# A layer's output projection: weights loaded a stage earlier, code written out, four buffers, no copies of the tile

## The chip, the cores and the metric

One core of a Trainium2 chip (trn2). The metric is the time of one execution on the device, in microseconds (us). Everything is float32 where this document speaks of it.

## What is computed

Two layers over 4096 tokens of width 256. Each layer is a mixer or an attention, a residual sum with a layer norm, and a mixture of experts with another residual sum and layer norm. The change is in the second layer, between its attention and its experts:

```python
x = _layernorm(x + _L1_attn_ref(x, Wq, bq, Wk, bk, Wv, bv, Wo, bo), axis=-1)
x = _layernorm(x + _L1_ffn_ref(x, Wr, br, W1, b1, g1, be1, W2, b2), axis=-1)

def _L1_attn_ref(x, Wq, bq, Wk, bk, Wv, bv, Wo, bo):
    ...
    out = jnp.einsum('bhts,bhsd->bhtd', att, V)
    out = out.transpose(0, 2, 1, 3).reshape(Bsz, t_len, d)
    return out @ Wo.T + bo

def _L1_ffn_ref(x, Wr, br, W1, b1, g1, be1, W2, b2):
    x_flat = x.reshape(-1, x.shape[-1])
    logits = (x_flat @ Wr + br) / max(ROUTER_TEMP, 1e-06)
    ...
```

The stage attend_out computes the last line of the attention (out @ Wo.T + bo), the residual sum, the layer norm (without scale and shift) and the product x @ Wr for the routing.

## The kernel before

The kernel is one sequence of stages, each a block in which the five engines run their own programs, with semaphores between them; a stage begins when the one before has ended on all engines. In order: mixer, mixer_out, dispatch0, experts0, combine0, attend, attend_out, dispatch1, experts1, combine1. The stage before the change is attend (the attention itself, L1675), the one behind it dispatch1, which starts with DMAs at L2643.

attend_out (L2070) goes over 32 tiles of 128 tokens by 256. A tile takes these steps:

- ScalarE copies the attention's tile o into ao_oc (L2185).
- TensorE transposes ao_oc in two halves into ao_pT (L2149); ScalarE moves that to ao_oT (L2191).
- TensorE multiplies ao_oT with the weights ao_w into ao_pO (L2156), four instructions.
- GpSimd adds the bias to the residual tile, ao_xb (L2131), and VectorE adds ao_pO and ao_xb to ao_res (L2222).
- VectorE takes statistics (L2224), aggregates them (L2226) and adds epsilon, ao_var (L2227). It waits for its own result after the first two. GpSimd raises ao_var to -0.5, ao_rs (L2126).
- VectorE normalizes ao_res into ao_xo (L2235). SyncE stores ao_xo in DRAM (L2111), ScalarE copies it to the resident tile x3, which is x in the profile (L2198).
- TensorE transposes ao_xo into ao_pX (L2163), ScalarE moves it to ao_xT (L2196), TensorE multiplies it with the router's weights into ao_pG (L2170), ScalarE moves the logits out (L2204).

The steps of different tiles are skewed: step s of a program does the first part of tile s, the next part of tile s-1 and so on. The helper steps (L433) writes out the first and the last few steps and runs those between in a loop whose body has two steps; addresses and the numbers that semaphores are compared with are computed in registers there. On TensorE a step does ao_pT of tile s-1, ao_pO of s-2, ao_pX of s-4 and ao_pG of s-5. On VectorE it does ao_res to ao_var of tile s-2 and then ao_xo of tile s-3. Every buffer exists twice. So ao_res of a tile waits for xo_done of the tile two back (L2221), and ao_xo waits for the store, the transpose and the copy of the tile two back (L2232 to L2234).

SyncE first loads ao_w (256 KB) and ao_bias (128 KB, broadcast to all partitions), and waits for both. GpSimd and TensorE wait for both, too. Then, per tile, SyncE issues one block of 256 KB of the experts' weights W1 and W2 into the large tile R (L2108), waits for ao_xo and stores it.

w13s and w2s are two resident tiles, of the same sizes as ao_w and ao_bias. They hold the weights of the first layer's shared expert, and are read last by TensorE in combine0, the stage ahead of attend. In attend, SyncE's program (L1767) loads three tables, waits for far_done from GpSimd's copies, stores and reloads the far part, and loads the residual rows x2.

## Time and profile before

| | us |
|---|---|
| three runs | 1419.38, 1415.66, 1420.30 |
| their median | 1419.38 |
| the profiled execution, its own time | 1413.6 |
| its span, from first to last instruction | 1411.4 |
| attend_out, first DMA issue to the next stage's | 1001.6 to 1080.1 |

Busy over the whole span: TensorE 81%, its weight loads 52%, VectorE 65%, ScalarE 40%, GpSimd 41%. A profile row gives times from the start of the span. PE is TensorE's matmuls, PEld its weight loads, DVE VectorE, ACT ScalarE, POOL GpSimd, SP SyncE; a q behind a name is the engine's queue. PEclk is the granted clock of TensorE in parts of full speed. A matmul's end is modelled, so starts are firmer than ends.

### The profile page before, as it was taken

How to read it: one execution, taken by the hardware profiler on the slowest of the kernel's cores; microseconds unless marked ns; L12 is line 12 of the kernel's file. 1: busy time of each engine (PE TensorE's matmuls, PEld its weight loads, DVE VectorE, ACT ScalarE, POOL GpSimd, SP SyncE). 2: the span in 40 equal slices, each digit the busy share in tenths (PEclk: the TensorE clock that was granted, in tenths of full speed). 3: DMA queues.
4: the chain of work that ended last, by engine and by line, in shares of the span. 5: the costliest groups of instructions: out<-in, count | busy, mean ns of one | idle time of the engine just before them, and what ended most of it. 6: DMA issues, size and time to landing. Idle time of an engine off the chain costs nothing. (4 is left out here: it accounts for less than half of the span.)

```text
span 1411.4 us, 22751 instructions
## 1 busy us (share of the span) xinstructions
PE 1138.7 (81%) x4693; PEld 737.6 (52%) x4693; DVE 917.2 (65%) x2778; ACT 562.8 (40%) x1388; POOL 574.4 (41%) x581
## 2 busy tenths in 40 slices
PE   7999947977699999996689988949494489999910
PEld 3434316964478887773334434423373267777710
DVE  4667655738744444443788986848677777777737
ACT  3554536513645554542022220001363346555623
POOL 0000011101065555535777609109262147777622
PEclk9999977978699999998888999979797589999965
DMA  5000021129055555556344404040265123333363
GB/s 197 1 0 0 0 75 62 47 74 305 9 159 163 159 159 157 154 131 235 107 138 120 131 30 71 13 123 0 75 182 175 21 72 108 106 105 101 93 233 150
DMA packets 111128, 149.65 MB, mean 106 GB/s; under 512 B 37328, under 2 KB 90928, under 8 KB 110144
## 3 DMA queue, kind: packets, MB, share of 16 engines
q1 hardware_dynamic: 90306, 90.13, 19.7%
q0 software_dynamic: 20736, 58.49, 15.3%
q8 instruction: 41, 0.67, 0.2%
q14 instruction: 45, 0.36, 0.1%
HBM read 100.49 MB, written 48.08 MB: 105 GB/s over the span
## 5 line engine op out<-in xcount | busy, mean ns | idle before, releaser
L761 POOL DMA_INDIRECT e_xg<-x_d,slot_tok x144 | 136.3, 947 | 133.3 <-DVE e_wcol L859 96.3
L798 PE MATMUL e_pH<-R,e_xT 128*128 x576 | 153.6, 390 | 1.2 <-DVE e_xT L854 0.9
L1361 POOL DMA_INDIRECT R<-y_d,slot_of x128 | 125.2, 978 | 61.0 <-issue 37.5
L2278 POOL DMA_INDIRECT e_xg<-x_d,slot_tok x80 | 77.3, 966 | 73.8 <-SPq L2268 34.9
L798 PEld LDWEIGHTS e_pH<-R,e_xT 128*128 128x128 f32 x576 | 99.3, 192 | 14.9 <-issue 6.3
L864 DVE TENSOR_TENSOR e_hh<-e_sg,e_pH 128x128 f32<-128x128 f32 x144 | 41.5, 288 | 87.3 <-ACT e_sg L828 85.7
L854 DVE COPY e_xT<-e_pX 128x256 f32<-128x256 f32 x144 | 61.1, 424 | 49.6 <-PE e_pX L788 31.7
L2283 POOL DMA_INDIRECT y_d<-e_yo,slot_dst x80 | 79.0, 987 | 30.5 <-issue 20.7
L2311 PE MATMUL e_pH<-R,e_xT 128*128 x320 | 86.9, 396 | 4.7 <-DVE e_hb L2420 3.0
L2328 PE MATMUL e_pY<-R,e_hT 128*128 x320 | 90.4, 405 | 0.0
L427 POOL TENSOR_TENSOR mx_y_rs<-mx_y_var,half 128x32 f32<-128x32 f32 x1 | 5.4, 5432 | 204.9 <-DVE mx_y_var L418 204.9
L838 ACT ACTIVATE e_yo<-e_pY,e_wcol 128x256 f32<-128x256 f32 x144 | 68.3, 475 | 49.2 <-DMA y_d<-e_yo 33.6
L811 PE MATMUL e_pY<-R,e_hT 128*128 x288 | 86.8, 383 | 0.0
L1527 PE MATMUL c_pQ<-w_qkv,c_lhs 128*128 128x512 f32 x128 | 73.1, 699 | 0.6 <-ACT c_lhs L1573 0.6
L828 ACT ACTIVATE e_sg<-e_pH 128x128 f32<-128x128 f32 x144 | 39.9, 277 | 80.4 <-PE e_pH L798 80.2
L238 PE MATMUL mx_pA<-x,mx_w_in 128*128 x128 | 61.3, 635 | 13.1 <-DMA x<-in_xT 6.6
L2347 ACT ACTIVATE e_xT<-e_pX 128x256 f32<-128x256 f32 x80 | 30.7, 384 | 96.0 <-PE e_pX L2303 95.9
L2356 ACT ACTIVATE e_hT<-e_pHT,be,g 128x128 f32<-128x128 f32 x160 | 64.9, 454 | 5.6 <-issue 2.6
L2311 PEld LDWEIGHTS e_pH<-R,e_xT 128*128 128x128 f32 x320 | 56.7, 198 | 12.1 <-issue 7.1
L788 PE MATMUL e_pX<-ident_sb,e_xg 128*128 128x128 f32 x288 | 56.3, 278 | 7.2 <-DMA e_xg<-x_d,slot_tok 6.3
L1865 POOL TENSOR_TENSOR R<-w_qkv,x 128x256 f32<-128x256 f32 (+1 forms) x20 | 36.0, 1838 | 62.7 <-DVEq L2043 62.7
L2328 PEld LDWEIGHTS e_pY<-R,e_hT 128*128 128x128 f32 x320 | 54.2, 189 | 13.7
(371 smaller groups left out, 2667.3 us busy)
## 6 DMA issues: line engine op xcount, KB each, us to landing
y_d<-e_yo SPq DMA_DIRECT2D x144, 128.0 KB
R<-in_W SPq DMA_DIRECT2D x32, 256.0 KB
R<-y_d SPq DMA_DIRECT2D x16, 512.0 KB, 8.1
x<-in_x SPq DMA_DIRECT2D x1, 4096.0 KB, 14.4
x_d<-mx_work SPq DMA_DIRECT2D x8, 512.0 KB, 3.0
x<-x_d SPq DMA_DIRECT2D x8, 512.0 KB, 7.7
R<-in_w13T SPq DMA_DIRECT2D x1, 4096.0 KB, 17.3
R<-in_rope SPq DMA_DIRECT2D x4, 1024.0 KB, 11.5
```

Of the source, the lines that this page charges most:

```text
L238: mm = pe.matmul(ring[n % 2][:, :], w_in[:, k, m * P:(m + 1) * P], xin[:, k, bass.ds(b * L + g * 512, 512)], start=k == 0, stop=k == KD - 1)
L761: pool.indirect_dma_start(xg[t % 8][:, :], None, T["x1_d"], bass.IndirectOffsetOnAxis(ap=T["slot_tok"][:, t:t + 1], axis=0)).then_inc(x_in ...
L798: mm = pe.matmul(pH[r][:, 0:D], xT[r][:, k, :], w, start=k == 0, stop=k == KD - 1)
L811: pe.matmul(pY[r][:, 0:D], hT[r][:, :], w, start=True, stop=True).then_inc(y_full, 1)
L838: act.activation(yo[r][:, :], pY[r][:, 0:D], ACT.Identity, scale=wcol[(q - 3) % 8][:, :]).then_inc(y_done, 1)
L1361: pool.indirect_dma_start(yg[t % RING][:, k * D:(k + 1) * D], None, T["y_d"], bass.IndirectOffsetOnAxis(ap=T["slot_of"][:, t, k:k + 1], ax ...
L1527: mm = pe.matmul(pQ[u % 2][:, :], lhs[u % 2][:, k, :], w[:, k, 0:2 * D], start=False, stop=k == KD - 1)
L2278: pool.indirect_dma_start(xg[s % 8][:, :], None, T["x3_d"], bass.IndirectOffsetOnAxis(ap=T["slot_tok"][:, s:s + 1], axis=0)).then_inc(x_in ...
L2283: pool.indirect_dma_start(T["y_d"], bass.IndirectOffsetOnAxis(ap=T["slot_dst"][:, t:t + 1], axis=0), yo[t % YO][:, :], None).then_inc(y_st ...
L2311: mm = pe.matmul(pH[r][:, 0:D], xT[r][:, k, :], row(w1[:, :, k, :], e), start=k == 0, stop=k == KD - 1)
L2328: mm = pe.matmul(pY[r][:, 0:D], hT[r][:, k, :], row(w2[:, :, k, :], e), start=False, stop=k == KD - 1)
L2356: ins = act.activation(hT[r][:, k, :], pHT[r][:, k * P:(k + 1) * P], ACT.Gelu, scale=g1[:, k, bass.ds(e, 1)], bias=be1[:, k, bass.ds(e, 1)])
```

## The change

- ao_w and ao_bias go. The weights woT are loaded into w13s and the bias into w2s by SyncE in attend, behind the three tables, with a semaphore of their own, wo_in. GpSimd and TensorE wait for it in attend_out; SyncE no longer does.
- The copy ao_oc goes: TensorE transposes from o. The copy into x3 goes: VectorE writes ao_xo straight to x3, and the store and the transpose read x3.
- All five programs are written out for 32 tiles instead of a loop of two steps. Waits are against constants.
- ao_xb and ao_res have four buffers (RING), ao_mv, ao_var and ao_rs one column per tile. ao_oT, ao_xT and the four PSUM tiles keep two. One semaphore counts all stores; only SyncE waits for it, at the end.
- VectorE's step does ao_xo of tile s-3 first, then ao_res to ao_var of tile s-1. On TensorE a step does ao_pT of tile s, ao_pO of s-1, ao_pX of s-5, ao_pG of s-6.

```diff
@@ attend, sync
                     sp.dma_start(dst, src).then_inc(tabs, 16)
+                sp.dma_start(T["w13s"][:, :, :], W["woT"].rearrange("(k p) n -> p k n", p=P)).then_inc(T["wo_in"], 16)
+                sp.dma_start(T["w2s"][:, :], W["bo"].partition_broadcast(P)).then_inc(T["wo_in"], 16)
                 sp.wait_ge(far_done, 6)
@@ attend_out
+    RING = 4
...
+        w, bias = T["w13s"], T["w2s"]
+        xb, res = ([sb(f"{nm}{i}", [P, D]) for i in range(RING)] for nm in ("xb", "res"))
+        oT, xT = ([sb(f"{nm}{i}", [P, KD, P]) for i in range(2)] for nm in ("oT", "xT"))
         st = [sb(f"st{i}", [P, 6]) for i in range(2)]
+        mv, var, rs = sb("mv", [P, BL, 2]), sb("var", [P, BL]), sb("rs", [P, BL])
@@ sync
+                for t in range(BL):
+                    dst, src = ((T["w1"], W["W1"]), (T["w2b"], W["W2"]))[t % 2]
+                    sp.dma_start(dst[:, t // 2, :, :], src.rearrange("e (k p) n -> p e k n", p=P)[:, t // 2, :, :]).then_inc(T["w1_in"], 16)
+                    sp.wait_ge(xo_done, t + 1)
+                    sp.dma_start(T["x3_d"].rearrange("(p i) d -> p i d", i=BL)[:, t, 0:D], x3[:, t, :]).then_inc(stored, 16)
+                sp.wait_ge(stored, 16 * BL)
@@ gpsimd
+                pool.wait_ge(T["x2_in"], 16)
+                pool.wait_ge(T["wo_in"], 32)
+                for s in range(BL + 2):
+                    if s < BL:
+                        if s >= RING:
+                            pool.wait_ge(res_done, s - RING + 1)
+                        pool.tensor_tensor(xb[s % RING][:, :], x2b[:, s, :], bias[:, :], ALU.add).then_inc(xb_done, 1)
+                    if s >= 2:
+                        t = s - 2
                         pool.wait_ge(var_done, t + 1)
+                        pool.tensor_tensor(rs[:, t:t + 1], var[:, t:t + 1], T["half"][:, 0:1], ALU.pow).then_inc(rs_done, 1)
@@ tensor
+                pe.wait_ge(T["wo_in"], 32)
+                for s in range(BL + 6):
+                    if s < BL:
+                        if s >= 2:
+                            pe.wait_ge(oT_done, s - 1)
+                        for k in range(KD):
+                            mm = pe.transpose(pT[s % 2][:, k * P:(k + 1) * P], o[:, s, k * P:(k + 1) * P], ident[:, :])
+                        mm.then_inc(oT_full, 1)
+                    if 0 <= s - 1 < BL:
+                        t = s - 1
                         pe.wait_ge(oT_done, t + 1)
+                        if t >= 2:
+                            pe.wait_ge(res_done, t - 1)
...
+                    if 0 <= s - 5 < BL:
+                        t = s - 5
+                        pe.wait_ge(xo_done, t + 1)
+                        if t >= 2:
+                            pe.wait_ge(xT_done, t - 1)
...
@@ scalar
+                for s in range(BL + 7):
+                    if s < BL:
                         act.wait_ge(oT_full, s + 1)
+                        if s >= 2:
+                            act.wait_ge(y_full, s - 1)
+                        act.activation(oT[s % 2][:, :, :].rearrange("p k n -> p (k n)"), pT[s % 2][:, 0:D],
+                                       ACT.Identity).then_inc(oT_done, 1)
+                    if 0 <= s - 5 < BL:
...
+                    if 0 <= s - 7 < BL:
...
@@ vector
+                own = Chain(dve, own_sem)
+                for s in range(BL + 4):
+                    if 0 <= s - 3 < BL:
+                        t = s - 3
+                        dve.wait_ge(rs_done, t + 1)
+                        dve.tensor_scalar(x3[:, t, :], res[t % RING][:, :], mv[:, t, 0:1], rs[:, t:t + 1],
+                                          ALU.subtract, ALU.mult).then_inc(xo_done, 1)
+                    if 0 <= s - 1 < BL:
+                        t = s - 1
+                        dve.wait_ge(y_full, t + 1)
                         dve.wait_ge(xb_done, t + 1)
+                        if t >= RING:
+                            dve.wait_ge(xo_done, t - RING + 1)
+                        dve.tensor_tensor(res[t % RING][:, :], pO[t % 2][:, 0:D], xb[t % RING][:, :], ALU.add).then_inc(res_done, 1)
+                        dve.wait_ge(res_done, t + 1)
+                        own.step(dve.bn_stats(st[t % 2][:, :], res[t % RING][:, :]))
+                        own.step(dve.bn_aggr(mv[:, t, :], st[t % 2][:, :]))
+                        dve.tensor_scalar(var[:, t:t + 1], mv[:, t, 1:2], EPS, None, ALU.add).then_inc(var_done, 1)
```

## Rows read from the trace of the kernel before

**Rows 1.** By stretch: length, busy us per engine (x instructions), PEclk, DMA share, GB/s.
```profile
1005.00:1009.00 4.00, 3.85 (x12) 2.90 (x13) 0.59 (x2) 1.47 (x5) 1.43 (x3) 0.50 0.23 66
1015.00:1070.00 55.00, 50.66 (x308) 38.55 (x306) 40.90 (x129) 35.37 (x127) 32.88 (x52) 1.00 0.61 184
1180.00:1200.00 20.00, 20.00 (x102) 15.34 (x101) 15.85 (x62) 12.18 (x32) 15.30 (x16) 1.00 0.36 110
```

**Rows 2.** Timeline of the start: start us, us, engine, line, tiles, [idle before].
```profile
1002.08 0.46 SPq L2100 DMA_DIRECT2D ao_bias<-in_bo  x1
1002.31 0.72 ACT L2185 ACTIVATE ao_oc<-qk 128x256 f32<-128x256 f32 x2 [11.74 <-PEq L2137]
...
1005.10 1.11 PE L2149 MATMUL ao_pT<-ident_sb,ao_oc 128*128 128x128 f32 x4 [16.73 <-DMA ao_bias<-in_bo]
...
1008.37 0.43 DVE L2222 TENSOR_TENSOR ao_res<-ao_pO,ao_xb 128x256 f32<-128x256 f32 x1 [7.24 <-PE ao_pO L2156]
...
1009.87 0.42 DVE L2222 TENSOR_TENSOR ao_res<-ao_pO,ao_xb 128x256 f32<-128x256 f32 x1
```

**Rows 3.** Groups by line, 1001 to 1079: xcount, busy us, mean ns, idle before.
```profile
L2149 PE MATMUL ao_pT<-ident_sb,ao_oc 128*128 128x128 f32 x64 | 13.7, 300 | 16.7 <-DMA ao_bias<-in_bo 16.7
L2222 DVE TENSOR_TENSOR ao_res<-ao_pO,ao_xb 128x256 f32<-128x256 f32 x32 | 13.6, 425 | 13.0 <-PE ao_pO L2156 10.6
L2235 DVE TENSOR_SCALAR ao_xo<-ao_res,ao_mv,ao_rs 128x256 f32<-128x256 f32 x32 | 13.2, 413 | 3.7 <-issue 2.3 <-DMA x_d<-ao_xo 0.3 <-POOL ao_rs L2126 0.3
...
L2198 ACT ACTIVATE x<-ao_xo 128x256 f32 x26 | 10.6, 408 | 0.0
...
L2163 PEld LDWEIGHTS ao_pX<-ident_sb,ao_xo 128*128 128x128 f32 x64 | 6.4, 140 | 19.2 <-DVE ao_xo L2235 13.0 <-issue 6.3
```

**Rows 4.** Timeline of two tiles in the middle: TensorE's order, VectorE's two waits.
```profile
1037.62 0.43 PE L2163 MATMUL ao_pX<-ident_sb,ao_xo 128*128 128x128 f32 x2
...
1037.78 0.42 DVE L2222 TENSOR_TENSOR ao_res<-ao_pO,ao_xb 128x256 f32<-128x256 f32 x1 [0.29 <-PE ao_pO L2156]
...
1037.89 0.55 PE L2170 MATMUL ao_pG<-w_route,ao_xT 128*128 128x16 f32 x4
...
1038.29 0.41 PE L2149 MATMUL ao_pT<-ident_sb,ao_oc 128*128 128x128 f32 x2
...
1038.54 1.03 PE L2156 MATMUL ao_pO<-ao_w,ao_oT 128*128 128x256 f32 x4
...
1039.35 0.41 DVE L2235 TENSOR_SCALAR ao_xo<-ao_res,ao_mv,ao_rs 128x256 f32<-128x256 f32 x1 [0.16 <-issue]
```

**Rows 5.** Timeline of the tail: VectorE's chain, the last tile, the next stage.
```profile
1071.77 0.42 DVE L2222 TENSOR_TENSOR ao_res<-ao_pO,ao_xb 128x256 f32<-128x256 f32 x1
...
1072.22 0.43 DVE L2224 BATCH_NORM_STATS2 ao_st<-ao_res 128x6 f32<-128x256 f32 x1
...
1072.81 0.18 DVE L2226 BATCH_NORM_AGGREGATE ao_mv<-ao_st 128x2 f32<-128x6 f32 x1 [0.16 <-DVE ao_st L2224]
...
1073.21 0.41 DVE L2235 TENSOR_SCALAR ao_xo<-ao_res,ao_mv,ao_rs 128x256 f32<-128x256 f32 x1
...
1073.76 0.42 DVE L2222 TENSOR_TENSOR ao_res<-ao_pO,ao_xb 128x256 f32<-128x256 f32 x1
...
1080.06 0.34 SPq L2643 DMA_DIRECT2D b<-in_b  x1
```

**Rows 6.** Two queue lines of SyncE in attend: ns, first and last start.
```profile
L1769 SPq DMA_DIRECT2D at_cntf<-in_cntf x1: 529/529/529, 850.8 to 850.8; - x1
...
L1771 SPq DMA_DIRECT2D far_d<-R x1: 331/331/331, 862.4 to 862.4; - x1
```

**Rows 7.** The line of ao_res over all tiles: duration ns min/median/max.
```profile
L2222 DVE TENSOR_TENSOR ao_res<-ao_pO,ao_xb x32: 424/425/426, 1008.4 to 1073.8; 128x256 f32<-128x256 f32 x32
```

**Rows 8.** The line of the row stores (L2111): issue to landing.
```profile
DMA to landing us min/median/max: 1.7/2.0/3.6
```

**Rows 9.** The page's queues: packets, MB, share of 16 engines' span.
```profile
q8 instruction: 41, 0.67, 0.2%
```

More of the change, by code:

```diff
@@ L2098, in _ @@
             def _(sp):
-                sp.dma_start(w[:, :, :], W["woT"].rearrange("(k p) n -> p k n", p=P)).then_inc(w_in, 16)
-                sp.dma_start(bias[:, :], W["bo"].partition_broadcast(P)).then_inc(w_in, 16)
-                sp.wait_ge(w_in, 32)
-                for i in range(2):
-                    sp.sem_inc(stored[i], 16)
-                def body(s, h, q, on):
-                    for dst, src in (((T["w1"], W["W1"]), (T["w2b"], W["W2"]))[q],):
-                        sp.dma_start(dst[:, bass.ds(h, 1), :, :], src.rearrange("e (k p) n -> p e k n", p=P)[:, bass.ds(h, 1), :, :]
-                                     ).then_inc(T["w1_in"], 16)
-                    sp.wait_ge(xo_done, s + 3)
-                    sp.dma_start(T["x3_d"].rearrange("(p i) d -> p i d", i=BL)[:, bass.ds(s, 1), 0:D]
-                                 .rearrange("p i d -> p (i d)"), xo[q][:, :]).then_inc(stored[q], 16)
@@ L2113, in _ @@
-                steps(sp, BL, 0, 2, body)
-                for i in range(2):
-                    sp.wait_ge(stored[i], 16 * (BL // 2 + 1))
+                for t in range(BL):
[3 more added lines that the diff above has]
+                    sp.dma_start(T["x3_d"].rearrange("(p i) d -> p i d", i=BL)[:, t, 0:D], x3[:, t, :]).then_inc(stored, 16)
@@ L2147, in body @@
                         pe.wait_ge(oT_done, t + 1)
+                        if t >= 2:
+                            pe.wait_ge(res_done, t - 1)
                         for k in range(KD):
-                            mm = pe.transpose(pT[r][:, k * P:(k + 1) * P], oc[r][:, k * P:(k + 1) * P], ident[:, :])
-                        mm.then_inc(oT_full, 1)
-                    if on(2):
-                        t, r = s - 2, q
-                        pe.wait_ge(oT_done, t + 3)
-                        pe.wait_ge(res_done, t + 1)
-                        for k in range(KD):
-                            mm = pe.matmul(pO[r][:, 0:D], oT[r][:, k, :], w[:, k, :], start=k == 0, stop=k == KD - 1)
-                        mm.then_inc(y_full, 1)
@@ L2158, in body @@
-                    if on(4):
-                        t, r = s - 4, q
-                        pe.wait_ge(xo_done, t + 3)
+                            mm = pe.matmul(pO[t % 2][:, 0:D], oT[t % 2][:, k, :], w[:, k, :], start=k == 0, stop=k == KD - 1)
+                        mm.then_inc(y_full, 1)
+                    if 0 <= s - 5 < BL:
[3 more added lines that the diff above has]
+                            pe.wait_ge(xT_done, t - 1)
+                        for k in range(KD):
+                            mm = pe.transpose(pX[t % 2][:, k * P:(k + 1) * P], x3[:, t, k * P:(k + 1) * P], ident[:, :])
+                        mm.then_inc(xT_full, 1)
@@ L2161, in body @@
+                    if 0 <= s - 6 < BL:
+                        t = s - 6
                         pe.wait_ge(xT_done, t + 1)
+                        if t >= 2:
+                            pe.wait_ge(lg_done, t - 1)
                         for k in range(KD):
-                            mm = pe.transpose(pX[r][:, k * P:(k + 1) * P], xo[r][:, k * P:(k + 1) * P], ident[:, :])
-                        mm.then_inc(xT_full, 1)
-                    if on(5):
-                        t, r = s - 5, (q - 5) % 2
-                        pe.wait_ge(xT_done, t + 3)
-                        pe.wait_ge(lg_done, t + 1)
-                        for k in range(KD):
-                            mm = pe.matmul(pG[r][:, 0:E_], xT[r][:, k, :], T["w_route"][:, k, :], start=k == 0, stop=k == KD - 1)
+                            mm = pe.matmul(pG[t % 2][:, 0:E_], xT[t % 2][:, k, :], T["w_route"][:, k, :], start=k == 0, stop=k == KD - 1)
@@ L2210, in _ @@
+                act.wait_ge(lg_done, BL)
             @block.vector
             def _(dve):
[L2212 to L2236 removed]
```

105 lines of the change are left out of this document (12 added, 93 removed).

## The prediction

> **What bounds the kernel now.** The changed stage, attend_out, lies between the issue of its first weight load (1001.6 us, by the table of times) and the first DMA issue of the next stage (1080.06 [rows 5]) of a span of 1411.4 us. I first read the table by stretches [rows 1]. From 1015 to 1070 us TensorE is busy for 50.66 of 55 us at a granted clock of 1.00, VectorE for 40.90, the DMA share is 0.61: nothing is plainly idle and nothing plainly full, so busy shares don't settle what sets the pace. The idle times by line do [rows 3]: TensorE stands 16.7 us ahead of its first transpose until ao_bias has landed, and later its loads for ao_pX stand 13.0 us for VectorE's ao_xo, while VectorE's ao_res stands 10.6 us for TensorE's ao_pO (7.24 of them before the first one [rows 2]). Two engines that wait for each other in turn are a ring, not one full engine. Last I read the timeline of single tiles [rows 2, 4, 5]. The first ao_res starts at 1008.37, the last at 1073.76: 31 periods in 65.39 us, 2.11 us each.
>
> **Part 1: weights and bias loaded during the attention.** The bias is issued at 1002.08 and the first transpose starts at 1005.10 [rows 2]. ScalarE, which waits for no load, starts its copy at 1002.31 [rows 2], so the engines are in the block by then. I let the first transpose start at 1002.2, between 1001.7 (just after the first issue) and 1002.5. From first transpose to first ao_res it is 1008.37 - 1005.10 = 3.27 us, at a granted clock of 0.50 [rows 1, 2]: two transposed tiles and one product. Their order is the same afterwards, so I keep the 3.27. The start gains **2.9 us** (2.6 to 3.4). In the attention the two new DMAs stand on SyncE's queue behind three table loads and ahead of the wait for far_done. The last table load is issued at 850.8, the next DMA of the queue only at 862.4 [rows 6], so two issues of about 0.46 us [rows 2] and 384 KB that now land within 1005.10 - 1001.6 = 3.5 us fit into the gap. Cost 0; if that cover were gone, 0.9 us of issue.
>
> **Part 2: the pace of a tile.** VectorE's own chain, from starts in the tail, which is written out already [rows 5]: ao_res to statistics 0.45 (0.42 of work and 0.03 between two instructions), to aggregate 0.59 (its wait of 0.16 for its own result stays), to ao_xo 0.40 (the variance lies between), and ao_xo 0.41. With 0.03 behind it that is 1.88 us. What comes on top: 0.14 from the end of ao_xo (1073.21 + 0.41) to the next ao_res (1073.76) instead of 0.03. This is the wait of ao_res for xo_done of the tile two back, which is the instruction just before it; the new code asks for the tile four back, long done. So the written-out tail runs at 1.99 us, and 1.88 without this wait. In the loop 0.16 of "issue" stands ahead of one ao_xo (1039.35) and 0.29 for ao_pO ahead of the other tile's ao_res (1037.78) [rows 4]. The 0.16 is in one tile of two, where registers are computed; the tail has none. The 0.29 is the ring: TensorE must see the ao_xo just made, transpose it, route, transpose the next tile and multiply before the next ao_pO is there. New, TensorE transposes tile s-5 in step s, and VectorE finishes it in its step s-2, so this edge has more than one period of slack. What is left is **1.88 us**: the same five instructions with ao_xo put first, and no result of another engine asked for less than one period after it is made.
>
> Can the others keep up? TensorE by starts [rows 4]: ao_pX to ao_pG 0.27, ao_pG to ao_pT 0.40, ao_pT to ao_pO 0.25, and the four matmuls of ao_pO 0.22 each if one takes the 0.38 to 0.40 of the profile: (1.03 - 0.38)/3 = 0.22, 0.87 in all. Sum 1.79 us. GpSimd is busy 32.88 of 55 us, 1.26 us a tile; ScalarE 35.37, 1.36, and loses two copies of 0.41 [rows 1, 3]. ScalarE has room now, so the copies taken alone gain 0; their removal only drops waits for them. With four ao_xb GpSimd runs further ahead, beside other VectorE work: ao_res takes 424 to 426 ns in all 32 tiles [rows 7] with GpSimd busy 60% of the time, so it costs nothing.
>
> The first period stays 1.50 us (1008.37 to 1009.87 [rows 2], no ao_xo in it): 1.50 + 30 x 1.88 = 57.9 us in place of 65.4, a gain of **7.5 us**. Bounds: 3.9 us at the tail's pace, rounded up to 2.00 (1.5 + 60.0 = 61.5); 10.2 us at TensorE's 1.79 (1.5 + 53.7 = 55.2).
>
> **Part 3: DMAs and the end.** One weight block and one row of the result are issued per tile, as before. The 184 GB/s of [rows 1] become 184 x 2.11/1.88 = 207, the share of 0.61 becomes 0.68: higher, not full. No engine waits for a store any more, only SyncE at the end. From the last ao_res to the next stage's first DMA it is 1080.06 - 1073.76 = 6.30 us [rows 5]; the work in it is the same in number and order. 0, between -0.3 (no register work) and +1.6 (a store that lands after 3.6 us instead of the median 2.0 [rows 8]). All behind the stage depends on its output and moves with it; the second experts' stage has TensorE busy 20.00 of 20.00 us at clock 1.00 [rows 1], so nothing there swallows an earlier start.
>
> **Sum:** 2.9 + 7.5 + 0 = 10.4 us. The profiled execution took 1413.6 us (span 1411.4 and 2.2 around it) and would take 1403.2. The median of the runs is 1419.38, 5.8 us above it; with the same difference 1409.0.
>
> **Where busy share and spacing disagree.** By busy time TensorE needs 50.66/55 x 2.11 = 1.95 us a tile [rows 1], by the spacing of starts 1.79. The Trainium skill (Perfetto Trace Analysis, Identifying the Most-Contended Engine) says that matmul busy time is a poor measure because matmuls are pipelined, and that the busy share of the weight loads is the better one. Here that is 38.55 of 55 us, 70%, beside 92% for the matmuls. By that rule TensorE has room and the sum stays 10.4; by the matmul share it would be rival A.
>
> **Rivals.**
> A. TensorE is the bound. For it: 92% busy, and 1.99 us a tile even in the tail [rows 1, 5]. Against it: the spacing [rows 4]. At 1.95 the gain is 65.4 - (1.5 + 58.5) = 5.4, with the start 8.3 us: 1411.1. At 2.00 it is 6.8 us: 1412.6. Chance 0.15.
> B. The pace doesn't move: a wait of the new order (variance to GpSimd and back, say) takes the ring's place at 2.1 us. Only the start is gained: 1416.5. For it: every hand-over of the ring is still there. Against it: each has a period of slack. Chance 0.07.
> C. The start doesn't move, because another engine enters the block late: 1419.4 - 7.5 = 1411.9. Against it: the idle time names ao_bias alone [rows 3]. Chance 0.03.
> D. Slower: programs must be fetched. A loop of two tiles becomes 32 tiles of code on five engines, at a DMA share of 0.68. If one tile in four ended in an exposed fetch of 2.0 us (the median landing of a store in this stage [rows 8]), 8 x 2.0 = 16 us: 1425. It ends above 1419.4 from six such stalls on. Against it: the second experts' stage is written out on TensorE, VectorE and ScalarE and has TensorE fully busy [rows 1], though at a DMA share of 0.36. Chance 0.04. The Trainium skill (Runtime: NRT & Kernel Launch, Instruction fetch mechanics) says that straight-line code is fetched ahead in blocks of 16 KiB and mostly hidden, and that taken branches can stall. The page's 41 packets of 0.67 MB [rows 9] are blocks of that size; whether they hide in this stage no row shows. By it D is empty.
>
> **How the numbers follow.** Forecast 0.71: 1409.0, by itself 1405 to 1412, since the runs before lie 4.6 us apart and the bounds of start and tail add 1 to 2. The range of 8 in 10 takes in A up to 1415 and ends at 1404 below. A measurement of this kernel tells 0.3%, 4.3 us, from no change. Faster by more (below 1415.1): forecast, A and C, 0.89, less 0.03 for their upper ends: 0.86. Within: B and this 0.03, 0.10. Slower: D, 0.04.
>
> **What the changed kernel's profile would show.** Start: the first transpose near 1002.2, no wait of TensorE for a DMA, the first ao_res near 1005.4. Pace: ao_res 1.88 us apart with VectorE's gaps at 0.03 to 0.16, and TensorE idle in small pieces; if A is right VectorE waits for ao_pO in every tile. End: the last ao_res near 1063.3, the next stage's first DMA near 1069.7, all behind it earlier by 10.4. Wrong would be: "issue" gaps of over 0.5 us (D), a last store that lands 2 us later than now, a later stage that takes longer than before.

## The result and the profile after

The changed kernel's median is 1396.12 us (four executions, 1393.86 to 1402.80), that of the kernel before beside it 1418.33 (four). The ratio is **0.985** (95% interval 0.982 to 0.988): 22 us less. The profiled execution took 1402.8 us, its span is 1401.0, TensorE's mean granted clock 0.89 as before.

The page of the changed kernel, busy times over the span, and its instruction queue:

```profile
PE 1133.8 (81%) x4693; PEld 741.3 (53%) x4693; DVE 912.0 (65%) x2778; ACT 544.7 (39%) x1324; POOL 577.5 (41%) x581
...
q8 instruction: 43, 0.70, 0.2%
```

TensorE is as busy as before in share; what went is time. ScalarE loses the copies. The instruction queue moved 43 packets where it had 41 [rows 9].

In the table, attend_out runs from its first DMA issue to the next stage's.

| profiled execution, us | before | after | gain | predicted |
|---|---|---|---|---|
| attend_out begins | 1001.63 | 1008.63 | | |
| issue to first ao_res | 6.74 | 3.30 | 3.4 | 2.9 |
| first to last ao_res | 65.39 | 50.83 | 14.6 | 7.5 |
| last ao_res to next stage | 6.30 | 7.52 | -1.2 | 0 |
| attend_out | 78.43 | 61.65 | 16.8 | 10.4 |
| next stage to end of span | 331.3 | 330.7 | 0.6 | 0 |

The stage begins 7.0 us later than before, through differences in the stages ahead of it. So this one pair of spans differs by 10.4 us only, 16.8 + 0.6 - 7.0, and looks exactly like the forecast. It isn't: the stage gained 6.4 us more.

The timeline of the start (columns as in rows 2):

```profile
1008.63 0.40 SPq L2095 DMA_DIRECT2D R<-in_W  x1
...
1008.69 1.09 PE L2122 MATMUL ao_pT<-ident_sb,qk 128*128 128x128 f32 x4 [13.29 <-PEq L1760]
...
1009.38 0.81 ACT L2156 ACTIVATE ao_oT<-ao_pT 128x256 f32<-128x256 f32 x2 [11.79 <-PE ao_pT L2122]
...
1009.82 2.07 PE L2130 MATMUL ao_pO<-w13s,ao_oT 128*128 128x256 f32 x4
...
1011.93 0.42 DVE L2186 TENSOR_TENSOR ao_res<-ao_pO,ao_xb 128x256 f32<-128x256 f32 x1 [3.79 <-PE ao_pO L2130]
```

The first transpose starts 0.06 us after the first DMA issue, and no engine waits for a DMA. From the first transpose to the first ao_res it is 3.24 us, as before (3.27), and for the same reason: the granted clock in the first row below is 0.50, the lower of its two levels (1.2 GHz). By stretch (columns as in rows 1):

```profile
1008.00:1012.00 4.00, 3.27 (x10) 2.43 (x11) 0.21 (x2) 0.77 (x2) 2.10 (x3) 0.50 0.27 68
1012.00:1020.00 8.00, 8.00 (x44) 6.77 (x43) 6.78 (x24) 2.96 (x8) 5.46 (x9) 0.90 0.33 102
1020.00:1062.00 42.00, 42.00 (x298) 38.25 (x297) 37.87 (x128) 20.69 (x74) 34.09 (x51) 1.00 0.80 243
```

From 1020 to 1062 us the matmuls of TensorE are busy for 42.00 of 42 us and its weight loads for 38.25, where they were busy for 50.66 and 38.55 of 55 [rows 1]. The DMA share is 0.80 instead of 0.61.

VectorE in one tile of the first third (compare [rows 5]):

```profile
1016.98 0.42 DVE L2186 TENSOR_TENSOR ao_res<-ao_pO,ao_xb 128x256 f32<-128x256 f32 x1
1017.42 0.43 DVE L2188 BATCH_NORM_STATS2 ao_st<-ao_res 128x6 f32<-128x256 f32 x1
1017.89 0.18 DVE L2189 BATCH_NORM_AGGREGATE ao_mv<-ao_st 128x2 f32<-128x6 f32 x1
1018.10 0.15 DVE L2190 TENSOR_SCALAR ao_var<-ao_mv 128x1 f32<-128x1 f32 x1
1018.17 0.40 DVE L2178 TENSOR_SCALAR x<-ao_res,ao_mv,ao_rs 128x256 f32<-128x256 f32 x1
1018.49 0.42 DVE L2186 TENSOR_TENSOR ao_res<-ao_pO,ao_xb 128x256 f32<-128x256 f32 x1
```

ao_res comes 1.51 us after ao_res. To the statistics it is 0.44, to the aggregate 0.47 (before: 0.59), to ao_var 0.21, to x 0.07, and from the start of x to the next ao_res 0.32, although x lasts 0.40: it starts before x is reported ended. Of the 31 periods the first is 1.99; then come 12 of 1.51 to 1.60, 17 of 1.70 or 1.71, and a last one of 1.53. The 1.70 are set here, by TensorE (compare [rows 4]):

```profile
1020.18 0.38 PE L2138 MATMUL ao_pX<-ident_sb,x 128*128 128x128 f32 x2
1020.40 0.52 PE L2146 MATMUL ao_pG<-w_route,ao_xT 128*128 128x16 f32 x4
1020.76 0.41 PE L2122 MATMUL ao_pT<-ident_sb,qk 128*128 128x128 f32 x2
1021.01 1.03 PE L2130 MATMUL ao_pO<-w13s,ao_oT 128*128 128x256 f32 x4
1021.88 0.38 PE L2138 MATMUL ao_pX<-ident_sb,x 128*128 128x128 f32 x2
```

ao_pX to ao_pG 0.22, to ao_pT 0.36, to ao_pO 0.25, to the next ao_pX 0.87. None has idle time ahead of it. Why VectorE can run at 1.53 for 12 tiles before TensorE's 1.70 holds it is argued and not measured: ao_pX and ao_pG enter TensorE's steps only five and six steps late, and ao_pO can lie up to two tiles ahead of VectorE.

The tail:

```profile
1062.76 0.42 DVE L2186 TENSOR_TENSOR ao_res<-ao_pO,ao_xb 128x256 f32<-128x256 f32 x1
...
1065.26 0.51 SPq L2097 DMA_DIRECT2D x_d<-x  x1
...
1067.19 0.18 ACT L2168 ACTIVATE logits<-ao_pG 128x16 f32<-128x16 f32 x1 [0.69 <-PE ao_pG L2146]
1070.28 0.33 SPq L2592 DMA_DIRECT2D b<-in_b  x1
```

The last store is issued at 1065.26; the last logits are out at 1067.37, but the next stage begins at 1070.28, 5.02 us behind the last store. Before, it was 3.07 us. SyncE's wait for the stores (2.1 us before), from its waits, and the stores' landing times, from their line:

```profile
SPq L2087 <- DMA x_d<-x: 4.1, 1, 4.1
```

```profile
DMA to landing us min/median/max: 1.8/2.9/4.6
```

The median store takes 2.9 us to land, where it was 2.0 [rows 8]. What the last rows wait for shows in the DMA packets. A packet of 16 KB of the instruction queue runs from 1067.27 to 1068.23. Behind it, until 1069.35, packets of 1 KB (weight blocks and rows both go in these) follow one another with about one of the 16 DMA engines at work, and the others are idle. The stretch from 1067 to 1068.3 (the instruction queue in it: packets, MB, share) and the microsecond from 1068 (columns as in rows 1; a share of 0.06 is one engine of 16):

```profile
q8 instruction: 1, 0.02, 4.6%
...
1068.00:1069.00 1.00, 0.00 (x0) 0.00 (x0) 0.00 (x0) 0.00 (x0) 0.00 (x0) 0.62 0.05 8
```

So fifteen engines are through by then. That the sixteenth first carried the fetched code, and then its share of the last weight block and row, is the reading that fits; the packets don't name their engine.

### The profile page after: what moved, and what is told of

It reads as the page before. It is cut to its first block and busy times, and to the rows that moved or that the text cites. A ratio compares the mean times of both kernels' runs of the same rounds, so it can differ in the third digit from the quotient of the medians.

```text
span 1401.0 us, 21745 instructions
## 1 busy us (share of the span) xinstructions
PE 1133.8 (81%) x4693; PEld 741.3 (53%) x4693; DVE 912.0 (65%) x2778; ACT 544.7 (39%) x1324; POOL 577.5 (41%) x581
## 5 line engine op out<-in xcount | busy, mean ns | idle before, releaser
L2277 PEld LDWEIGHTS e_pY<-R,e_hT 128*128 128x128 f32 x320 | 54.2, 189 | 13.7
```

Source lines behind the costliest of these rows:

```text
L2277: mm = pe.matmul(pY[r][:, 0:D], hT[r][:, k, :], row(w2[:, :, k, :], e), start=False, stop=k == KD - 1)
```

## The experiments

The kernel before ran beside each. Its median was 1415.04, 1414.59, 1414.89 and 1415.32 us in the four series (first to fourth below); an interval is that of the ratio to it. "Stage" is attend_out in the profile, as in the table. The mean pace is first to last ao_res over 31; the steady pace is what most periods take.

**First series: one part at a time.** Three kernels go from the old kernel towards the new one, and the changed kernel stands beside them.

a1_again is the changed kernel.

> The changed kernel once more. In its profile attend_out took 61.7 us (first DMA issue of the stage to that of the next) beside 78.4 before, 16.8 less, while the medians differ by 22.2 us, and the stages ahead of attend_out came 7.0 us later than in the profile of before. Theory 1 (earlier stages vary from execution to execution, the change does nothing there): attend_out again 61.7 within 0.3, the start of attend_out anywhere from 995 to 1010 us, and the time about 17 us below before. Theory 2 (the change also shortens something outside attend_out): attend_out 61.7 again, and the time again 21 us or more below before, with the difference in one nameable stage.

Measured 1393.48 us, ratio 0.984 (0.982 to 0.986), 21.6 us less; stage 61.71, begun at 1001.62 like that of before; mean pace 1.64. With the same beginning the span is 16.8 us shorter. The time is theory 2's, but no stage is found in which the rest lies.

l1_loads is the old kernel with the weights and the bias loaded in attend:

```diff
+                sp.dma_start(T["w13s"][:, :, :], W["woT"]....).then_inc(T["wo_in"], 16)
+                sp.dma_start(T["w2s"][:, :], W["bo"]....).then_inc(T["wo_in"], 16)
...
-                sp.wait_ge(w_in, 32)
```

> The kernel before with one part of the change: weights and bias loaded in the attention into w13s and w2s, the loops as they were. Both theories: the first transpose comes 2.9 us earlier, attend_out takes 75.5 us instead of 78.4, the pace stays at 2.11 us a tile. A rival (the start is not set by the weights): 78.4.

Stage 75.88, 2.55 less, at an unchanged mean pace of 2.11. The median is 1410.79, the ratio 0.997 (0.996 to 0.998). The step is confirmed, and nothing is lost in attend: the next DMA of SyncE's queue is issued 11.60 us behind the last table load in both kernels (862.43 - 850.83, and 857.79 - 846.19), and VectorE's instructions of attend start at the same distances, to 0.01 us, through the first 100 us of the stage. The first transpose starts 0.79 us behind the stage's first issue, in the changed kernel 0.06: here ScalarE's first copy still stands ahead of it.

l2_written has, besides, all steps written out:

```diff
-                steps(dve, BL, 5, 2, body)
+                written_out(BL, 5, 2, body)
```

> As the one before, and the five programs of attend_out written out with the same order, buffers and copies. The prediction's steps: no registers computed, 0.16 us in every second tile gone and the pace that of the tail of before, 1.99 to 2.00 us: 3.4 to 3.9 us less, attend_out 71.8 us. Rival (the loop costs more than the register work seen): a pace of 1.9 or less, 69 us or less. Rival (the ring alone sets the pace): 2.05 or more, 74 us.

Stage 72.16, steady pace 1.98; median 1408.25, ratio 0.995 (0.992 to 0.997). This is the pace that the tail of the old kernel already had, 1.99 [rows 5]. VectorE in one tile:

```profile
1035.06 0.42 DVE L2220 TENSOR_TENSOR ao_res<-ao_pO,ao_xb 128x256 f32<-128x256 f32 x1
1035.52 0.43 DVE L2222 BATCH_NORM_STATS2 ao_st<-ao_res 128x6 f32<-128x256 f32 x1
1036.09 0.18 DVE L2224 BATCH_NORM_AGGREGATE ao_mv<-ao_st 128x2 f32<-128x6 f32 x1
1036.31 0.15 DVE L2225 TENSOR_SCALAR ao_var<-ao_mv 128x1 f32<-128x1 f32 x1
1036.49 0.41 DVE L2233 TENSOR_SCALAR ao_xo<-ao_res,ao_mv,ao_rs 128x256 f32<-128x256 f32 x1
1037.03 0.43 DVE L2220 TENSOR_TENSOR ao_res<-ao_pO,ao_xb 128x256 f32<-128x256 f32 x1
```

0.46, 0.57, 0.22, 0.18 and 0.54 us: the same chain as in rows 5. Two of its periods are longer, 2.34 and 2.17 us, without a wait for another engine in the chain; why stays open.

l3_nohold leaves out, besides, what hold adds in this stage: one semaphore increment, hold's only instruction, on VectorE between the statistics and the aggregate, and others on ScalarE and GpSimd.

```diff
-                        hold(dve, T)
```

> As the one before, and the five semaphore increments named held taken out of the programs (one on VectorE between statistics and aggregate, three on ScalarE, one on GpSimd). They count something nobody waits for. The prediction gave them nothing: same time as the kernel with only the code written out. New theory: the increment on VectorE stands between two instructions of the chain that sets the pace, and costs the difference of 0.12 us between the 0.59 of before and the 0.47 that the changed kernel shows from statistics to aggregate: pace 1.87, attend_out 3.7 us shorter than with the increments.

The distance is now 0.46 instead of 0.57, and the steady pace 1.87 instead of 1.98:

```profile
1036.91 0.43 DVE L2218 BATCH_NORM_STATS2 ao_st<-ao_res 128x6 f32<-128x256 f32 x1
1037.37 0.18 DVE L2219 BATCH_NORM_AGGREGATE ao_mv<-ao_st 128x2 f32<-128x6 f32 x1
```

The wait for VectorE's own result still stands ahead of the aggregate and shows no time. So the gap of 0.16 in rows 5, which I had read as that wait, was the increment. But the stage is 71.98, hardly shorter than that of l2: four periods took 2.2 to 3.2 us. (The median, 1405.99, is 2.3 below that of l2; the ratios, 0.992 with 0.989 to 0.995 here, overlap.) Its stores have two buffers, and VectorE waits for them (line of the store; who waited: us, times):

```profile
  DVE ao_xo L2228: 3.6, 5
...
DMA to landing us min/median/max: 1.7/1.9/4.2
```

The median store lands in 1.9 us, so the pace alone doesn't make these waits. Each follows a packet of 16 KB of the instruction queue. There are four such packets in the stage, from 1014.79, 1030.94, 1050.48 and 1066.25 us, of 1.7 to 1.8 us each, and the instructions that waited start at 1017.86, 1034.03 and 1053.50, and at 1069.21 and 1070.25. The page counts these packets in the time of the same 16 DMA engines as those of the rows. That the fetch of code holds up the rows is read from this order in time; no run moved a packet. In the changed kernel no engine but SyncE at the end waits for a store.

**Second series: the stage by itself, the ring, the copies.** d1_before_twice and d2_after_twice compute attend_out a second time from the same inputs, with the stage's semaphores cleared between; all else is the kernel before and the changed one. The second pass has no other stage's start or end in it.

```diff
             attend_out(nc, T, W)
+            with nc.Block() as block:
+                @block.gpsimd
+                def _(pool):
+                    pool.sem_clear(stage_sems)
+            attend_out(nc, T, W, "ap_")
```

> The kernel before, with attend_out run twice in a row on the same data (a block that clears semaphores between). The profiles put the gain of the change in attend_out at 16.7 us (78.4 to 61.7), the times of executions without a look at the instructions at 21.6 us. Theory P (the profile's stage time holds): before twice minus after twice is 16.7 x 2 plus what is outside the stage. If the other 5 us lie outside, that is 16.7 x 2 + 5 = 38 us; if they are only the spread of executions, 33 us. Theory Q (the stage itself gains 21.6 us when nobody looks): 43 us. This kernel alone: about 79.5 us over before.

> The changed kernel with attend_out twice in a row. Theory P: 62.7 us over the changed kernel (61.7 and about 1 between), that is 1456 us, with before twice at 1494 if before is at 1415. Theory Q: before twice minus this is 43 us.

Measured 1491.53 us (ratio 1.055, 1.053 to 1.056) and 1454.33 (1.028, 1.027 to 1.030). The second pass adds 76.9 us to the kernel before (1491.53 - 1414.59) and 60.8 to the changed one (1454.33 less 1393.48 of a1 in the first series). Difference 16.1: a stage costs 16 us less even where nothing around it differs (the second pass of d1 loads its weights itself, that of d2 finds them loaded). Between the two doubled kernels it is 37.2 us, which is theory P's 33 to 38; theory Q's 43 falls. In the two profiles, from the last ao_res of the first pass to that of the second, it is 78.72 and 61.20 us, 17.5 less. So four to six of the 21.6 us between a1 and the kernel before lie outside the stage, or are spread.

r2_ring2 is the changed kernel with two ao_xb and ao_res:

```diff
-    RING = 4
+    RING = 2
```

> The changed kernel with RING = 2: two buffers for ao_xb and ao_res in place of four. The prediction's step: ao_res then waits for the ao_xo just ahead of it, 0.11 us a tile more. New theory from the profile of the changed kernel: without the wait ao_res starts before ao_xo has ended (0.34 us after its start of 0.41), with it 0.55 after its start, so 0.21 a tile: VectorE's chain 1.53 + 0.21 = 1.74, just over TensorE's 1.70, and attend_out 31 x 1.74 - 50.9 = 3 us longer, 64.7 us. Rival (TensorE alone sets the pace): 61.7 to 62.2.

Stage 65.20, steady pace 1.75, as the new theory had it; median 1399.36, ratio 0.989 (0.988 to 0.991).

```profile
1031.24 0.15 DVE L2190 TENSOR_SCALAR ao_var<-ao_mv 128x1 f32<-128x1 f32 x1
1031.31 0.40 DVE L2178 TENSOR_SCALAR x<-ao_res,ao_mv,ao_rs 128x256 f32<-128x256 f32 x1
1031.85 0.42 DVE L2186 TENSOR_TENSOR ao_res<-ao_pO,ao_xb 128x256 f32<-128x256 f32 x1
```

ao_res now waits for the x just ahead of it, and starts 0.54 us after it; with four buffers 0.32 to 0.34. The wait is worth 0.22 us a tile, twice the prediction's 0.11. From ao_var to x it is 0.07 us as in the changed kernel, where l2 had 0.18: there the copy, store and transpose of an older tile were waited for as well.

c_copies puts both of ScalarE's copies back into the changed kernel, with four buffers each:

```diff
+                    act.activation(oc[t % RING][:, :], o[:, t, :], ACT.Identity).then_inc(oc_done, 1)
...
+                        act.activation(x3[:, t, :], xo[t % RING][:, :], ACT.Identity).then_inc(x3_done, 1)
...
+                        if t >= RING:
+                            dve.wait_ge(stored[t % RING], 16 * (t // RING))
+                            dve.wait_ge(xT_full, t - RING + 1)
+                            dve.wait_ge(x3_done, t - RING + 1)
```

> The changed kernel with ScalarE's two copies of the tile put back (four buffers each for ao_oc and ao_xo, so that nothing waits for them closely, and ao_xo waits again for store, transpose and copy, of the tile four back). The prediction gave the copies 0. If ScalarE's busy time counted, 0.38 + 0.38 + 0.18 + 0.42 + 0.41 = 1.77 us a tile would be the bound and the pace rise from 1.70 to 1.77: 64 us. Theory: instructions of ScalarE start before the one ahead has ended, so it has room; VectorE's chain rises by 0.11 to 1.64 through the three further waits, still under TensorE's 1.70: attend_out 61.7 to 62.7 us.

Median 1397.10, ratio 0.987 (0.985 to 0.989), stage 61.57 against 61.65 and 61.71. That sum hides two things. From first to last ao_res it is 50.68 us, where profiles of the changed kernel have 50.34 to 50.91: the copies cost nothing in the pace. At the start they cost 1.1 us: the first transpose waits for the first copy (0.88 us behind the issue), and the first ao_res comes 4.43 us behind it instead of 3.30. A shorter tail, 6.46 us, makes up for it. ScalarE in one tile:

```profile
1030.02 0.39 ACT L2174 ACTIVATE ao_xT<-ao_pX 128x256 f32<-128x256 f32 x1 [0.36 <-PE ao_pX L2142]
1030.31 0.41 ACT L2176 ACTIVATE x<-ao_xo 128x256 f32<-128x256 f32 x1
1030.61 0.18 ACT L2180 ACTIVATE logits<-ao_pG 128x16 f32<-128x16 f32 x1
1030.67 0.42 ACT L2156 ACTIVATE ao_oc<-qk 128x256 f32<-128x256 f32 x1
1030.98 0.38 ACT L2167 ACTIVATE ao_oT<-ao_pT 128x256 f32<-128x256 f32 x1
```

Five instructions of 1.78 us in all take 1.34 us, from 1030.02 to 1030.98 + 0.38, and ScalarE waited 0.36 us ahead of the first.

The same profile prices the three waits ahead of ao_xo inside one kernel, as they begin with the fifth tile (t >= RING). The fourth tile and the fifth:

```profile
1015.44 0.15 DVE L2207 TENSOR_SCALAR ao_var<-ao_mv 128x1 f32<-128x1 f32 x1
1015.51 0.40 DVE L2195 TENSOR_SCALAR ao_xo<-ao_res,ao_mv,ao_rs 128x256 f32<-128x256 f32 x1
...
1016.96 0.15 DVE L2207 TENSOR_SCALAR ao_var<-ao_mv 128x1 f32<-128x1 f32 x1
1017.14 0.41 DVE L2195 TENSOR_SCALAR ao_xo<-ao_res,ao_mv,ao_rs 128x256 f32<-128x256 f32 x1
```

From ao_var to ao_xo it is 0.07 us in the first four tiles and 0.18 in all behind them, and the period goes from 1.52 to 1.64 with it.

**Third series: the start, the end and the rest.** s1_loads_first issues two weight blocks per tile in the first six tiles, so that the last six stores have none ahead of them.

```diff
+                    for _ in range(2 if t < 6 else 1):
+                        if n < BL:
```

> The changed kernel with SyncE issuing two weight blocks per tile in the first six tiles, so that the last six rows of the result have no weight block ahead of them on the queue. In the changed kernel the last row is issued at 1065.26, the last logits are out at 1067.37, and the next stage starts only at 1070.28. Theory (the end waits for the last row, which lands late behind weight blocks at a DMA share of 0.80): it lands in about 2 us, attend_out ends 2 us earlier, 59.7 instead of 61.7. Rival (the landing is latency and not queueing): 61.7.

Stage 58.63; SyncE's last wait is 1.4 us, and from the last ao_res to the next stage it is 5.04. Median 1395.49, ratio 0.987 (0.986 to 0.989).

```profile
SPq L2087 <- DMA x_d<-x: 1.4, 1, 1.4
```

Not all of the 2.5 us to the changed kernel's 7.52 is the edit's. Profiles of the changed kernel themselves part here: 7.52, 7.50, 5.94 and 6.23 us (changed kernel, a1, a2, m1), with last waits of 4.1, 4.2, 2.6 and 2.9. In the first two a packet of 16 KB of the instruction queue ends 2.05 and 1.70 us ahead of the next stage, with 1 KB packets behind it; in the last two and in s1 none runs ahead of the last rows. So 5.94 and 6.23 are to be set beside s1's 5.04: about 1 us. With such a packet it is 6.59 to 7.52 without the edit (changed kernel, a1, r2, h2, w1) and 5.54 and 6.28 with it (b1, b2 below). So the weight blocks ahead of the last rows cost about 1 us, and the fetched code 0.4 to 1.6 by these rows, which is an estimate, as no run moved the packet.

w1_warm has TensorE do 13 matmuls of 512 columns near the end of attend, whose result nobody reads; they change nothing in the output.

```diff
+                pe.wait_ge(o_done, 8)
+                for _ in range(13):
+                    pe.matmul(bank[4][:, :], ident[:, :], pairs[0][:, 0:512], start=True, stop=True)
```

> The changed kernel, and in the attention, after its last product, TensorE does 13 matmuls of 512 columns whose result is not used, about 11 us of work beside VectorE's last additions. In the changed kernel TensorE starts attend_out at a granted clock of 0.50 and holds it for about 4 us. Theory (TensorE sets the pace of attend_out, and its clock was low because it had been idle): the clock is 1.00 from the first transpose on, first transpose to first ao_res 2.0 us instead of 3.2, attend_out 2 us shorter, 59.7. Rival (VectorE sets the pace): the start shortens by 1.2 and no more, 60.5. Rival (the clock falls again in the gap between the stages, or the extra matmuls hold up the end of the attention): 61.7 or more.

Stage 60.10; the first ao_res 2.27 us after the issue instead of 3.30. Median 1394.35, ratio 0.987 (0.985 to 0.989). The start gains 1.0 us as the first rival says, and the theory's 2 don't come: the clock falls again behind the start (last section), the first period takes 2.13 us, and from the issue to the last ao_res it is 53.5 us, where the changed kernel has 53.6 to 54.2.

b1_both is both.

> Both of the last two edits together: warm TensorE at the start and no weight block ahead of the last rows. If they add up: attend_out 57.7 us and about 4 us off the time of the changed kernel.

Stage 59.05 where 57.7 was expected; median 1390.62, the lowest of the study, ratio 0.982 (0.980 to 0.985). It overlaps that of a1.

m1_placed is the changed kernel with an unused array of 2056 rows in DRAM and one DMA of 16 rows into it ahead of all stages, so that what is allocated after it may lie elsewhere:

```diff
+        pad_d = dram("aa_pad_d", [2056, D])
```

> The changed kernel with one more internal DRAM tensor of 2 MB, of which 16 KB are written once at the start, so that other tensors may lie elsewhere. Kernels of this study with attend_out of nearly the same length differ by some 3.6 us in their median (1393.5 and 1397.1), and the stages ahead of attend_out by up to 7 us between profiles of one kernel. Theory (where the program and its tensors lie, and not attend_out, accounts for the 5 us that the stage doesn't): the time differs from the changed kernel's by 1 to 5 us either way, attend_out stays at 61.7. Rival (placement doesn't matter): within 1 us of the changed kernel's 1393.5.

Median 1394.98, 1.5 us above a1's, ratio 0.987 (0.985 to 0.989), stage 60.05 where 61.7 was expected.

**Fourth series.** m2_before_placed is the same edit in the kernel before.

> The kernel before with the same additional DRAM tensor of 2 MB and 16 KB write as in the placed variant of the changed kernel. Theory (the kernel before happens to lie badly and loses 3 to 5 us by that): 1410 to 1412 us beside 1415, attend_out 78.4 us as before. Rival (placement doesn't matter for it): within 1.5 us of before.

1415.42 us, ratio 1.0001 (0.999 to 1.001): the rival holds. This shift of the arrays moves the kernel before by nothing, so it gives no sign that their place explains the gain; it is the one shift that was tried.

a2_again and b2_both are the changed kernel and the version of b1 once more.

> The changed kernel a third time, on the chip of the others of this call. Attend_out 61.7 us; the time 20 to 22 us under before if the part outside the stage belongs to the change, about 17 if it was chance.

> The changed kernel with both further edits (warm TensorE, no weight block ahead of the last rows) once more. Its profile showed attend_out at 59.05 us, 2.7 less than the changed kernel. Theory: 2.5 to 4.5 us under the changed kernel of this call. Rival (what came out before was spread): the same within 1 us.

1393.48 us (0.986, 0.984 to 0.989; stage 59.58) and 1392.88 (0.984, 0.982 to 0.987; stage 58.44). b2 is 0.6 us under a2, so its rival holds.

The four profiles of the changed kernel (changed kernel, a1, a2, m1) show where its stage varies. From the second to the last ao_res all four take 48.84 us. The first period is 1.99, 2.07, 1.51 and 1.68, as the granted clock goes from 0.50 to 1.00 at 4.99, 5.11, 4.01 and 4.35 us behind the first issue, while TensorE works without a pause. The rest is the tail.

h2_hold_back is the changed kernel with VectorE's one increment back:

```diff
+                        hold(dve, T)
                         own.step(dve.bn_aggr(
```

> The changed kernel with the increment named held put back on VectorE between statistics and aggregate. Where VectorE sets the pace it costs 0.12 us a tile: the first 13 tiles go from 1.53 to 1.65. But TensorE's 1.70 a tile has to be worked off anyway. Theory (TensorE sets the end): attend_out 61.7 to 62.2. Rival (VectorE sets it): 31 x 0.12 = 3.7 us more, 65.4.

```profile
1031.79 0.43 DVE L2188 BATCH_NORM_STATS2 ao_st<-ao_res 128x6 f32<-128x256 f32 x1
1032.36 0.18 DVE L2190 BATCH_NORM_AGGREGATE ao_mv<-ao_st 128x2 f32<-128x6 f32 x1
```

The distance is 0.57 again, VectorE's own pace 1.63, and the stage 61.26; median 1396.18 (0.986, 0.983 to 0.988). From the second to the last ao_res it is 49.17 us instead of 48.84: with TensorE at 1.70 the increment costs 0.3 us and not 3.7. In l3 what its removal gained went into the waits for stores. It mattered for the sum of the chain, not by itself.

## Why the prediction was wrong

**The start** (Part 1): inside its range of 2.6 to 3.4. 2.9 predicted, 3.4 in the pair of profiles. The two loads cost nothing in attend. The first transpose was let start 0.57 us behind the first issue (1002.2 against 1001.63) and started after 0.06. That is the removed copy's doing: with the copy it is 0.79 in l1 and 0.88 in c_copies. So the copies, put at 0, were worth 0.7 to 1.1 us at the start, and 0 in the pace (c_copies).

**The pace** (Part 2): this step failed, at "What is left is **1.88 us**". VectorE's chain was mis-sized by 0.36 us, three terms of about 0.12:

| us from start to start | predicted | changed kernel | what made it |
|---|---|---|---|
| ao_res to statistics | 0.45 | 0.44 | its own result |
| to aggregate | 0.59 | 0.47 | hold's increment gone (l3, h2) |
| to x by way of ao_var | 0.40 | 0.28 | three waits gone (c_copies) |
| to the next ao_res | 0.44 | 0.32 | nothing waited for: starts before x ends (r2) |
| sum | 1.88 | 1.51 | |

The prediction has none of the three. The removal of hold stands in the diff and isn't in its sum; the gap of 0.16 had a name in the profile (a wait for VectorE's own result), and I took the name for the cause. That three waits ahead of ao_xo went was known, and they were put at nothing, without a reason given. And I took an instruction's duration plus 0.03 for the least distance; the rows show that one for an instruction that needs the result of the one ahead (0.46 after 0.43), and less for ao_res. The Trainium skill (Perfetto Trace Analysis, Optimizing Scalar/DVE Operations) says that part of a profiled duration, the acknowledgement of the write, overlaps with the next instruction. The rows agree: 0.32 to 0.34 us from the start of x to an ao_res whose waits are met, with x lasting 0.40.

So the other engine came next. **TensorE is the bound at 1.70 us**, which is rival A's mechanism at a size of its own: the spacing gave 1.79, the busy time 1.95 to 2.00. The starts in rows 4 were taken while TensorE waited in pieces, which the idle-free rows above show: 0.27, 0.40 and 0.25 became 0.22, 0.36 and 0.25. The busy share of the matmuls misled by 0.25 us a tile, the spacing by 0.09. Before, TensorE needed 1.70 of 2.11 us, 81%; the matmuls' share stood at 92% and that of the weight loads at 70%, so it lay between the two, and at the bound the weight loads are busy for 91% (38.25 of 42). That TensorE and no longer VectorE sets the length is shown by c_copies and h2: with VectorE at 1.64 and 1.63 a tile instead of 1.53 the time from the second to the last ao_res is 48.95 and 49.17 us instead of 48.84, and both have periods of 1.70 near the end. In sum, 1.99 + 12 x 1.53 + 17 x 1.70 + 1.53 = 50.8 us, as measured. The gain is 14.6 instead of 7.5 us. Even my bound of 10.2 was too low, since it put 1.79 on every tile. The first period, put at 1.50, went the other way: it was 1.99, and 1.51 to 2.07 from profile to profile, with the clock.

Rival B (another wait takes the ring's place) is seen in l3, in three of its periods, by the stores. The direct write to x3 keeps it out with two buffers (r2), and four buffers keep it out with the copies in place (c_copies). C (no gain at the start) fell with the 3.4 us there. D (slower, by instruction fetches) fell as stalls of the engines: two more packets in the instruction queue, and no period above 1.99 us in the profile. But a fetch stands ahead of every wait for a store in l3 and of the tails of 7.5 us: a price of the code on the DMA engines, which the prediction doesn't have.

**The end** (Part 3): 1.2 us were lost there, inside the 1.6 allowed, and the last store landed 2 us later than before (5.02 against 3.07 us to the next stage), which the prediction names as a sign of being wrong. Its own picture, a busier queue behind a quicker pace, is not enough: a2 has the same DMA share, 0.80, and a tail of 5.94 us, no longer than the 6.30 of before. The tails of 7.5 us go with the packet of fetched code. So the 0 of the forecast holds in two profiles of four, and that the others lie inside the range is luck. The DMA share went to 0.80 where I had worked out 0.68 from a pace of 1.88; 0.61 x 2.11/1.70 would be 0.76.

**From the stage to the median.** Adding 5.8 us to the forecast profile is the same as taking 10.4 us from the median shown, so it is not what failed. But of the changed kernel the profiled execution lies 6.7 us above the median, and the one of before 4.7 below it: attend_out began at 998.8 to 1010.3 us in the profiles of this study; from the first to the last e_wcol of experts0 it was 244.6 to 250.1 us, and attend took 151.5 to 155.9. A single execution can't carry a forecast of the whole time to better than that. Against the 12.9 us between 1409.0 and 1396.1, the step of the pace accounts for 7.1, the start for 0.5, the tail for -1.2; the median of before was 1.1 lower in the comparison than in the runs shown. The other 5.4 are spread and what is said next.

**What remains open.** The stage is on average 78.7 us in the profiles of before and m2 and 60.7 in those of the changed kernel, a1, a2 and m1: 18.0. Behind the stage it is 1.0 less, 331.7 against 330.7. Outside the span an execution has 2.1 to 2.2 us before and 1.8 now, 0.4 less. Of the 20 to 22 us between the medians, 0.5 to 3 stay without a place, and the doubled kernels, which give 16.1 a stage, leave 4 to 6 outside a pass. The stages ahead differ from execution to execution by more than that, in both directions, so single profiles can't place them. In attend the length goes with the granted clock during the last products: where it rises from 0.50 to 1.00 at 107.0 us behind the last table load, attend_out begins 150.8 us behind that load (before, a2); for 108.9 and 109.2 it is 151.7 and 151.9 (changed kernel, a1), for 110.1 it is 152.3 (m2). With an extra fall to 0.50 for 3.4 us, at about 35 us, it is 153.7 and 153.8 (d1, m1) and 155.0 (r2, h2). Both kernels have early and late rises, so no share of the gain is seen there; only profiled executions show it.

**A version that beats both?** s1 and w1 together (b1, b2) have a stage of 59.05 and 58.44 us, where the four profiles of the changed kernel have 59.6 to 61.7. The medians are 1390.62 and 1392.88 beside 1393.48 for the changed kernel. The stage is shorter by some 2 us on average; the time of the whole kernel doesn't separate them.

## What to carry to other kernels

Before a distance between two instructions is kept in a sum, ask which of its parts the change removes: a semaphore increment, three waits though long met, and a gap taken for needed between two independent instructions had 0.12 us each here, 0.36 of a forecast period of 1.88. Name every line of the diff, helpers too. Compare part by part: a sum that comes out the same (c_copies' stage, the pair of spans) can hide a loss and a gain. When a chain on one engine gets shorter, work out the next engine's floor from the spacing of starts in a stretch where it is not waiting, and let the range reach to that floor.

## What the runs showed of the hardware

- A VectorE instruction whose waits have long been met starts 0.06 to 0.08 us before the one ahead is reported ended (0.32 to 0.34 us after the start of one of 0.40, 0.07 after the start of one of 0.15). One that needs its result starts 0.03 us behind the end (0.46 after 0.43), and ao_res behind an x it waits for came 0.54 us after its start.
- One semaphore increment between two VectorE instructions took 0.11 us (0.57 against 0.46), and three waits that had long been met 0.11 us, behind an instruction of 0.15 (0.18 against 0.07). Ahead of ao_res, behind an x of 0.40, three waits stand too, and the 0.32 is reached with them.
- TensorE's granted clock in the first microseconds of a stage differed between profiles in which TensorE did the same. In w1 it was 0.90 in the first 2 us of the stage, after 1.75 us of idle time, then fell to 0.50 and came back, while TensorE worked without a pause:

```profile
999.00:1001.00 2.00, 1.75 (x9) 1.24 (x10) 0.00 (x0) 0.66 (x2) 2.00 (x3) 0.90 0.48 117
1001.00:1003.00 2.00, 2.00 (x8) 1.54 (x7) 1.19 (x4) 0.38 (x1) 0.56 (x2) 0.50 0.09 26
1003.00:1005.00 2.00, 2.00 (x10) 1.78 (x9) 1.65 (x6) 0.38 (x1) 1.14 (x3) 0.74 0.00 0
```

  In b1 it fell in the same way. In b2, with the same 13 matmuls and the same 1.75 us of idle time ahead of the first transpose, it stayed at 1.00 from 1000 to 1008 us, as in this row:

```profile
1002.00:1004.00 2.00, 1.60 (x9) 1.24 (x10) 0.00 (x0) 0.66 (x2) 1.80 (x3) 1.00 0.39 111
```

  So the extra matmuls gave a full clock at the first transpose in all three profiles, and in one of three the microseconds behind it.
- Straight-line code for 32 tiles on five engines, at a DMA share of 0.80, showed no stall of an engine for instructions in the changed kernel: TensorE was busy for 42.00 of 42 us. But each block of code is a packet of 16 KB that takes a DMA engine for 1 us and more (0.96 in the tail of the changed kernel, 1.7 to 1.8 in l3). Behind it rows landed late, and VectorE, where it waited for them, stood 0.4 to 1.0 us at a time (l3).
